# A decoder layer on eight cores: two early reads of a branch flag, and 32 small filler matmuls in the first norms

## The edit

The question for the third group is asked behind tile 6 of 8 of layer h1 instead of tile 7, and VectorE answers it one tile earlier. TensorE reads the answer for layer up ahead of the transposes of x2, behind 12 fillers, and VectorE gives that answer ahead of the residual sums. Between the six large fillers of the first norms and the first transposes of x1 stand 32 more of 128 columns each.

```diff
-    def keep_busy(pe, count):
+    def keep_busy(pe, count, cols=512):
         for _ in range(count):
-            nc.tensor.matmul(m.ps[:, 3, :], m.ident_bf[:, :], m.mask[:, 0:512], start=True, stop=True)
+            nc.tensor.matmul(m.ps[:, 3, 0:cols], m.ident_bf[:, :], m.mask[:, 0:cols], start=True, stop=True)
...
         v.wait_ge(m.xb, 1)
+        answer(0)
         for j, half in enumerate(HALVES):
             v.wait_ge(pj, j + 1)
...
-        answer(0)
         first, second = HALVES
         inverse(0, first, 0)
...
-            if mt == 7:
+            if mt == 6:
                 answer(2)
...
             nc.tensor.matmul(m.ps[:, O_BANK[0], :], m.ident_bf[:, :], m.mask[:, 0:512], start=True, stop=True)
+        first_needed = answer(0)
         for j in range(2):
             pe.wait_ge(x2r, j + 1)
...
-            hidden(h1, gate, H1_BANK, hl_r, free, exact, y_mm, lambda mt: ask(2) if mt == 6 else None)
+            hidden(h1, gate, H1_BANK, hl_r, free, exact, y_mm, lambda mt: ask(2) if mt == 5 else None)
...
-            low_needed = answer(i)
+            low_needed = answer(i) if i else first_needed
...
             conv["keep_busy"](pe, 6)
+            conv["keep_busy"](pe, 32, P)
             conv["transposes"](pe, 0)
```

## What the kernel has to compute

```python
x = _layernorm(x + conv_branch(x))                  # long convolution with its own layer norm
x = _layernorm(x + cross_attention(x, context))     # 16 heads, causal over x, 154 context rows
# feed forward, 256 -> 1024 -> 1024 -> 1024 -> 256
h = silu(tlin(x, w1_w, w1_s)) * tlin(x, w2_w, w2_s)
h = gelu(tlin(h, h1_w, h1_s))
h = gelu(tlin(h, h2_w, h2_s))
x = _layernorm(x + tlin(h, w3_w, w3_s))
```

## Where the time went without the edit

| | |
|---|---|
| time, median of 3 runs | 291.89 us (291.08 to 295.03) |
| the profiled execution | 294.62 us, its span 292.9 us on core 0; the cores' spans 284.3 to 292.9 us |
| PE (TensorE) busy | 253.0 us, 86% |
| DVE (VectorE) busy | 178.4 us, 61% |
| ACT (ScalarE) busy | 143.3 us, 49% |
| POOL (GpSimd) busy | 76.6 us, 26% |
| chain that ended last | PE 65%, DVE 12%, ACT 12%, issue 6% |
| granted clock of each core | 0.923 (core 0) to 0.953 |

### Profiler output for the unedited kernel

One profiled execution on the slowest core, in us unless ns is written; L12 is line 12 of the kernel. 1 busy time (PEld: TensorE's weight loads), 2 busy tenths in 40 slices (PEclk: granted clock), 3 DMA queues, 4 the chain that ended last, 5 costly groups with the idle time before them and its releaser, 6 DMA issues.

```text
span 292.9 us, 4603 instructions; the slowest of 8 cores (284.3 to 292.9 us)
## 1 busy us (share of the span) xinstructions
PE 253.0 (86%) x1706; PEld 154.3 (53%) x1708; DVE 178.4 (61%) x429; ACT 143.3 (49%) x247; POOL 76.6 (26%) x114
## 2 busy tenths in 40 slices
PE   6789775877989799999899999888999997999990
PEld 6426353753647222333333323556878875888880
DVE  1377699732787936877977899783358931021126
ACT  5291616576422463569987687645662110120121
POOL 7880540050000610121111123100653331053221
PEclk9897976879997956999999999999999999899997
DMA  6431053045321443346147269400000000000002
GB/s 137 128 121 40 2 41 10 0 141 148 84 87 67 145 106 93 115 152 221 63 137 233 66 200 297 152 1 4 0 4 2 0 0 6 0 2 0 0 2 72
DMA packets 13301, 22.56 MB, mean 77 GB/s; under 512 B 3032, under 2 KB 9337, under 8 KB 13273
## 3 DMA queue, kind: packets, MB, share of 16 engines
q1 hardware_dynamic: 7961, 10.27, 12.9%
q10 hardware_dynamic: 4224, 11.68, 12.5%
q0 software_dynamic: 1088, 0.22, 1.7%
HBM read 19.10 MB, written 3.13 MB: 76 GB/s over the span
## 4 chain that ended last, share of the span: by engine, by line
PE 65%; DVE 12%; ACT 12%; issue 6%; DMA 3%; SPq 0%; ACTq 0%; DVEq 0%
PE psum L1697 21%; PE psum L1330 7%; PE psum L1272 7%; PE psum L1313 6%; PE psum L1752 5%; DMA x<-in_x 3%; ACT probabilities L1143 3%; PE psum L879 3%; PE psum L836 3%; PE psum L1788 2%; DVE x L1193 2%; ACT x_by_chunk_in_blocks L381 2%; PE psum L848 2%; DVE ln_stats L494 2%; PE psum L601 1%
## 5 line engine op out<-in xcount | busy, mean ns | idle before, releaser
L1143 ACT ACTIVATE probabilities<-psum 128x1024 f32<-128x1024 f32 (+3 forms) x72 | 51.2, 741 | 27.2 <-PE psum L1313 26.5
L1193 DVE CUSTOM_DVE_ANT_0 x<-psum,causal_mask 128x410 bf16<-128x410 f32 x64 | 39.9, 634 | 17.5 <-PE psum L1272 17.3
L1272 PE MATMUL psum<-k_rows_early,q_rows 100*128 100x154 bf16 (+2 forms) x128 | 32.0, 310 | 3.4 <-DVE max_partial L1193 1.5
L1196 DVE TENSOR_REDUCE max_partial<-psum 128x1 f32<-128x512 f32 (+1 forms) x48 | 29.7, 618 | 7.6 <-PE psum L1272 7.3
L1082 POOL TENSOR_SCALAR_AFFINE_SELECT probabilities<-probabilities 128x256 f32<-128x256 f32 x32 | 14.0, 439 | 70.4 <-ACT probabilities L1143 70.3
L123 POOL TENSOR_TENSOR gated_low<-gated_raw,gated_high 128x512 fp32r<-128x512 f32 x14 | 18.1, 1291 | 48.3 <-DVE gated_high L1654 27.0
L1330 PE MATMUL psum<-probabilities,v_rows 128*32 128x512 f32 (+3 forms) x288 | 29.6, 484 | 0.2
L1697 PE MATMUL psum<-gelu_low,h_T_rounded 128*128 128x512 f32 x64 | 26.0, 406 | 1.9 <-issue 1.9
L1697 PE MATMUL psum<-gelu_high,h_T_rounded 128*128 128x512 f32 x64 | 25.9, 405 | 0.0
L1313 PE MATMUL psum<-q_rows,k_rows_early 103*128 103x512 bf16 (+1 forms) x80 | 25.1, 399 | 0.9 <-ACT probabilities L1143 0.5
L1272 PEld LDWEIGHTS psum<-k_rows_early,q_rows 100*128 100x128 bf16 x128 | 11.3, 100 | 27.0 <-DVE max_partial L1193 12.8
(11 more groups left out here) (237 smaller groups left out, 506.0 us busy)
## 6 DMA issues: line engine op xcount, KB each, us to landing
h_T_raw<-in_h_T ACTq DMA_DIRECT2D x16, 512.0 KB, 4.7
w_T_raw<-in_w_T ACTq DMA_DIRECT2D x6, 512.0 KB, 4.3
k_scratch<-parts SPq DMA_DIRECT2D x4, 384.0 KB, 3.2
x<-in_x SPq DMA_DIRECT2D x1, 1024.0 KB, 9.3
q_scratch<-parts SPq DMA_DIRECT2D x2, 384.0 KB, 7.0
k_rows_early<-k_scratch SPq DMA_DIRECT2D x3, 252.0 KB
q_rows<-q_scratch SPq DMA_DIRECT2D x3, 192.0 KB
k_rows_late<-k_scratch SPq DMA_DIRECT2D x3, 192.0 KB
```

Source lines behind the costliest of these rows:

```text
L1143: act.activation(PR[:, gs % RPS, pr, :, off:512], m.ps[:, b0:b0 + 2, off:512], ACT.Exp).then_inc(e_dn, 1)
L1193: v.tensor_tensor_reduce(masked[k % 2][:, 0:width], bank, m.mask[:, mask:mask + width], 1.0, LOWEST, ALU.add, ALU.max, mxp[:, h, tiles, c] ...
L1196: v.tensor_reduce(mxp[:, h, tiles, c], bank.rearrange("p (a b) -> p a b", a=number), AX_X, ALU.max).then_inc(red, 1)
L1272: mm = nc.tensor.matmul(m.ps[:, bank, col:col + kn], Q[0:MASKED, HG * n + h, P * i:P * i + P], keys(m, MASKED, HG * n + h, k0, kn), start= ...
```

## Timing with the edit

New time over old: 0.9911, so faster.

Over 12 runs of each the kernel takes 290.17 us (median, 287.41 to 292.98) and the one before 292.57 us (290.98 to 295.03); the ratio is 0.9911 with a 95% interval of 0.9884 to 0.9939, about 2.6 us less. These medians are of all runs and differ by 2.40 us; the ratio leaves out executions in the slower state that some executions of any kernel fall into.

A forecast was written before the change was run, and what follows sets the result against it. TensorE was taken to set the pace where the change acts. Minus 1.1 to 1.6, about 1.4 and 0.1 us, plus 0.3 us for an overrun, were summed to about minus 2.3 us: 289.6 us, range 287.5 to 292.8.

The forecast's parts named there:

- the stop at h2: Boundary of h1 and h2: TensorE's 1.87 us gap should mostly close with the answer one tile earlier, minus 1.1 to 1.6 us.
- a second price: Start of h2: some seven products 0.43 us apart instead of 0.23, about 1.4 us, should mostly go without the gap.
- reading layer up's answer earlier: Start of layer up: ScalarE's x_t_high releases TensorE there, so the earlier read was to give nothing.
- one CAST less: Norm's chain ahead of layer up: VectorE loses one CAST of 0.14 us, minus 0.1 us.
- the fillers just fit: Ahead of x1's transposes: 32 small fillers take 3.4 us of 3.4 us free; faster transposes give nothing.
- The overrun of 0.3 us: First norms: plus 0.3 us allowed in case the small fillers run past their 3.4 us space.
- The sum: Whole kernel: all terms together about minus 2.3 us, giving 289.6 us.
- The strongest way to slower: x1's transposes and h2: fillers cost 0.2 us each, transposes start 3 us late, h2's gap stays; then 294.5 us.

## Review

### Why the prediction was right, and where it missed

The kernel got 0.9% faster (ratio 0.9911, interval 0.9884 to 0.9939), about 2.6 us; 289.6 us were predicted, with a range of 287.5 to 292.8, and 290.17 were measured. The main cause is the one that was named: the flag that lets TensorE branch into layer h2 came too late. It gave 1.62 us of the 2.5 us that the stages lost in the median of the cores. With that part alone h1 to h2 fell from 31.5 to 29.9 us, and the ratio was 0.989 (0.981 to 0.997, five runs). The total is nearer than its terms were, and that part is luck.

- **That the stop at h2 was the tail of a read and a branch begun too late** was right. On core 0 the load of the flag started right behind the CAST with which VectorE writes it, the branch took 3.65 us and ended 1.7 us after TensorE had run dry. Asked a tile earlier the branch still takes 3.7 us but ends 0.3 us behind the last queued product. "Minus 1.1 to 1.6 us" measured 1.62 us.
- **That the gap has a second price, 1.4 us of half clock at the start of h2**, was mis-sized. It was read on core 0 alone. Core 0 had a granted clock of 0.65 in the first 4.5 us of h2, but only three of the eight cores of before had the slow products. Over the 32 profiled cores of the four kernels with the late answer (the one before and three variants of it) the stop was 1.47 to 2.10 us, and four cores had them, 1.6 us each. Of the 24 cores of the three kernels with a shorter stop (the whole change, the earlier question alone, and a variant in which the body that is nearly always taken stands directly behind the branch) none had. Four of 32 against none of 24 can be chance, so that the gap causes them is not shown. In the median of the cores they are worth nothing; what they cost the slowest core, which sets the time, stays open.
- **That reading layer up's answer earlier gives nothing on TensorE, because x_t_high (the rounded part of its input) releases up's first product**, failed. The first product is indeed released by ScalarE, but behind the first eight the ninth waited 0.70 to 1.02 us for its instructions. The load of the flag, which stood between the transposes and the branch, delayed the branch by 0.86 us and with it the next fetch. With this part alone up to h1 fell from 16.54 to 15.85 us. That VectorE wins 0.1 us by one CAST less was right: from the first output product to up 10.39 became 10.26 us.
- **That the fillers just fit and give nothing** was right for the norms (19.25 us before, 19.26 with the fillers alone) and wrong for the kernel. The overrun of 0.3 us didn't come: it was priced at half clock, 0.11 us for a small filler, and they ran at a granted clock of 1.00, where one takes about 0.06 us (26 of them took 1.61 us on core 0 of the kernel with the fillers alone). But their 64 instructions moved the code, and with them alone the stop in up went too, up to h1 15.89 us. The same 64 instructions put behind the output projection did the same (15.93 us), so it is neither their clock nor their place in the norms. In the whole change this and the earlier read remove the same stop, 0.76 us once and not twice.
- **The sum**, 2.3 us, is the low end of its own terms (1.1 to 1.6, 1.4 and 0.1, less 0.3, make 2.3 to 2.8). It is near the 2.6 measured because its errors met: 1.4 us for the clock that the median doesn't have, against 0.8 us in layer up that was not in the sum and 0.3 us of overrun that didn't come.
- **The strongest way to slower**, small fillers of 0.2 us that end 3 us late and a branch that keeps its stop as its own cost, was wrong in its first part, as a small filler took 0.06 us, and half true in its second: the branch does have its own 3.7 us, but it hides behind queued products once it can start early.

### What to carry to other kernels

A branch on data costs its engine the read of the flag and, if its target is far, a fetch of code: here 0.8 us and 3.2 to 4.0 us. Let the flag be ready that much ahead of the time when the queued work ends, or put the body that is nearly always taken directly behind the branch, so that the long jump needs no flag (with that alone, and the question as late as before, the ratio was 0.9903, 0.9849 to 0.9956). When a stop is put down to "issue", ask the trace for the sequencer's own records and for the packets of the instruction queue, and read it on all cores before pricing what follows it. A change that adds or removes instructions ahead of such a place can move the times at which code is fetched there: compare it against the same number of instructions put elsewhere before crediting what it was meant to do.

### What the runs showed of the hardware

- A stop of 0.70 to 1.02 us that code position alone made or removed: a 16 KB packet of the instruction queue started 0.5 us behind layer up's first product, just behind a branch, and the ninth product stood. With 64 more instructions 150 us ahead of it, or a few us ahead of it, the packet started 6 or 4 us ahead of up, and the stop was gone on all eight cores. The Trainium skill, page Runtime: NRT & Kernel Launch, section Instruction fetch mechanics, calls the crossing of a block border mostly hidden. Right behind a branch it was not, and there the measured 0.70 to 1.02 us decide.
- TensorE's sequencer ran about 4.2 us ahead of the products: after the change, on core 0, it reached the load of the third flag at 236.9 us, and the products queued ahead of it lasted until 241.1. A load and a branch of 0.8 + 3.2 to 3.8 us just about fit into that, which fits the 0.0 to 0.4 us of stop that remain.
- The same branch instruction took 0.07 to 0.09 us when not taken, 0.32 to 0.48 us over the body of up (64 products), and 3.2 to 4.0 us over the bodies of h1 (128 products) and of h2 with w3. In a long one on core 0 (3.65 us) one 16 KB packet of 1.08 us was in flight.
